# SyncE's table reads in a routed expert loop: one register load per tile instead of two, and the table made earlier

## The edit

The code of a tile is read once into one of eight registers, and both the W1 slice and the rows of the tile are addressed from it. All eight are loaded ahead of the first load of rows, and in the loop the register is loaded between the step's W1 issue and its issue of rows, with the W1 issue now first. The small product that makes the code row moves on TensorE from behind the fifth block's `rows_y` to behind its first product `w1(4)`, with another PSUM bank, and VectorE's part (`tables`, before `expert_table`) moves ahead of `block_stats(3)`; TensorE waits for the row before the fifth block's second product.

```diff
--- before.py
+++ after.py
@@ -323,7 +323,7 @@
         ps_xs = [bank[2], bank[3]]
         ps_up = [bank[4], bank[0]]
         ps_dn = [bank[5], bank[1]]
-        ps_code = bank[2]
+        ps_code = ps_2[3]
 
         x_dram = x.rearrange("b t d -> (b t) d").rearrange("(g p j) d -> g p j d", p=P, j=CH)
         out_dram = out.rearrange("b t d -> (b t) d").rearrange("(g p j) d -> g p j d", p=P, j=CH)
@@ -391,16 +391,18 @@
             sp.dma_start(down_w[:, :], down_dram).then_inc(down_in, 16)
 
 
+            codes = [None] * XRING
+
             def expert_weights(t):
                 if t >= URING:
                     sp.wait_ge(up_done, t - URING + 1)
-                e = (tile_code(sp, t) & (E - 1)) * H
+                e = (codes[t % XRING] & (E - 1)) * H
                 sp.dma_start(up_t[:, t % URING, :], up_dram[:, bass.ds(e, H)]).then_inc(upw_ld[t % URING], 16)
 
             def sorted_tile(t):
                 if t >= XRING:
                     sp.wait_ge(xsT_ready, t - XRING + 1)
-                row = (tile_code(sp, t) >> 3) * P
+                row = (codes[t % XRING] >> 3) * P
                 sp.dma_start(xs_in[:, t % XRING, :], xs_dram[bass.ds(row, P), :]).then_inc(xs_ld[t % XRING], 16)
 
             def load_group(g):
@@ -413,17 +415,21 @@
 
             sp.wait_ge(coderow_ready, 1)
             for t in range(URING):
+                codes[t] = tile_code(sp, t)
                 expert_weights(t)
+            for t in range(URING, XRING):
+                codes[t] = tile_code(sp, t)
             sp.wait_ge(sorted_out, 16 * NT)
             sp.wait_ge(carry_ready, 4)
             for t in range(XRING):
                 sorted_tile(t)
 
             for s in range(NTILE + CH):
-                if s + XRING < NTILE:
-                    sorted_tile(s + XRING)
                 if s + URING < NTILE:
                     expert_weights(s + URING)
+                if s + XRING < NTILE:
+                    codes[s % XRING] = tile_code(sp, s + XRING)
+                    sorted_tile(s + XRING)
                 g, r = divmod(s - LOAD_AT, CH)
                 if r == 0 and 0 <= g < LAST:
                     load_group(g)
@@ -992,7 +998,7 @@
                                             op0=ALU.is_equal, op1=ALU.mult))
                 V.tensor_reduce(code_col[:], code[:].rearrange("p n e -> p (n e)"), AX_X, ALU.add).then_inc(code_ready, 1)
 
-            def expert_table():
+            def tables():
                 dve.wait_ge(coderow_done, 1)
                 V.tensor_scalar(code_row[:], ps_code[0:1, 0:NTILE], float(E * (NTILE - 1)), None,
                                 ALU.add).then_inc(coderow_ready, 1)
@@ -1039,11 +1045,11 @@
             block_sum(3)
             block_stats(2)
             tile_order()
+            tables()
             block_stats(3)
             block_sum(4)
             block_sum(5)
             block_stats(4)
-            expert_table()
             block_sum(6)
             block_sum(7)
             copy_xs(0)
@@ -1243,15 +1249,16 @@
             inputs(7)
             carried(5)
             w1(4)
+            pe.wait_ge(code_ready, 1)
+            pe.wait_ge(y_ready, 4)
+            mm(ps_code[0:1, 0:NTILE], code_col[:, 0:1], ident[:, 0:NTILE], start=True, stop=True).then_inc(coderow_done, 1)
             rows_y(3)
             carried(6)
+            pe.wait_ge(coderow_ready, 1)
             w2(4)
             w1(5)
             carried(7)
             rows_y(4)
-            pe.wait_ge(code_ready, 1)
-            pe.wait_ge(outT_ready, NBLK - 1)
-            mm(ps_code[0:1, 0:NTILE], code_col[:, 0:1], ident[:, 0:NTILE], start=True, stop=True).then_inc(coderow_done, 1)
             w2(5)
             w1(6)
             rows_y(5)
```

## The computation

```python
xn = _layernorm(x)                       # 4096 tokens, D = 128

# recurrent branch: input products, a complex scan over time, output products
u  = einsum('btd,edh->ebth', xn, W_in) + b_in
h  = associative_scan(combine, (lam, gamma * (u[0] + i u[1])), axis=1)
o  = (h.real @ W_mid[0] + b_mid[0]) - (h.imag @ W_mid[1] + b_mid[1]) + u[2]
y  = gelu(o @ w1_w + w1_b) @ w2_w + w2_b + o
s  = layernorm(y) * ln_g + ln_b

# expert branch: the expert of a token is the argmax of its logits
one_hot = one_hot(argmax(xn @ Wg + bg), 8)
h   = gelu_tanh(einsum('td,edh->eth', xn, W1))
ffn = einsum('etd,te->td', einsum('eth,ehd->etd', h, W2), one_hot)

out = x + s * silu(ffn)
```

## Baseline

| | |
|---|---|
| median of 3 runs | 219.03 us (218.34 to 220.22) |
| the profiled execution's own time, and its span | 221.65 us, 219.9 us |
| busy: TensorE matmul / VectorE / ScalarE / GpSimd | 77% / 52% / 41% / 49% |
| code column ready on VectorE | 87.2 us |
| code row written | 100.1 us |
| first W1 issue, first issue of rows | 101.4 us, 106.1 us |
| first tile transpose on TensorE | 108.3 us |
| first and last start of a tile's first product | 110.3 us, 205.6 us |
| TensorE matmul busy in 125 to 150, 150 to 175, 175 to 200 us | 22.9, 19.8, 19.9 of 25 us |
| DMA engines' busy share in the same stretches | 0.58, 0.63, 0.67 |
| granted TensorE clock in the same stretches | 1.00, 1.00, 1.00 |
| SyncE's waits for scattered gates ahead of gate loads | 7.4 us in 4 waits |

### Profiler output for the unedited kernel

The page is one execution under the profiler, slowest core; times in us unless marked ns, Lnnn a source line. Parts: engine busy times, 40 slices in busy tenths (PEclk is TensorE's granted clock), DMA queues, the critical chain, the costliest instruction groups (busy, mean ns, idle before and its releaser), DMA issues.

```text
span 219.9 us, 4076 instructions
## 1 busy us (share of the span) xinstructions
PE 169.9 (77%) x1089; PEld 140.7 (64%) x1089; DVE 114.1 (52%) x397; ACT 90.8 (41%) x200; POOL 108.1 (49%) x176
## 2 busy tenths in 40 slices
PE   0299999999999922997296999888787778789900
PEld 0289989886356710653196998778676767679900
DVE  3976764999998018226154231334444444444652
ACT  3889841000753010347042364555444444446400
POOL 6899880487777776030004456443424242334540
PEclk9999958999999975599769799999999999999985
DMA  6999900011111110002524555556666666678324
GB/s 184 358 261 184 355 21 0 12 49 49 48 45 58 49 61 25 0 0 84 143 54 136 159 158 172 173 157 169 183 180 176 199 193 186 191 213 253 127 71 140
DMA packets 26438, 29.02 MB, mean 132 GB/s; under 512 B 3488, under 2 KB 18210, under 8 KB 26288
## 3 DMA queue, kind: packets, MB, share of 16 engines
q1 hardware_dynamic: 23440, 24.03, 39.3%
q0 software_dynamic: 2272, 4.27, 5.5%
q10 hardware_dynamic: 704, 0.46, 0.7%
HBM read 19.75 MB, written 9.45 MB: 133 GB/s over the span
## 4 chain that ended last, share of the span: by engine, by line
PE 61%; issue 10%; another core or an unknown queue 8%; POOL 5%; DMA 5%; DVE 4%; ACT 3%; SPq 2%; POOLq 0%; DVEq 0%
PE bank L1279 19%; PE bank L1292 14%; PE bank L1086 4%; PE bank L1087 4%; PE bank L1088 4%; PE bank L1202 3%; PE bank L1186 2%; PE bank L1209 2%; PE bank L1268 2%; PE bank L1104 2%; PE bank L1103 2%; POOL xn L501 1%; PE bank L1219 1%; SPq L358 1%
## 5 line engine op out<-in xcount | busy, mean ns | idle before, releaser
L587 POOL DMA_INDIRECT gate_rows<-rot,token x39 | 38.6, 989 | 74.0 <-DVE rot L1018 67.5
L1279 PE MATMUL bank<-xsT,up_t 128*128 128x128 f32 x312 | 45.4, 291 | 14.3 <-issue 12.4
L1279 PEld LDWEIGHTS bank<-xsT,up_t 128*128 128x128 f32 x312 | 40.0, 201 | 19.8 <-issue 17.9
L1292 PE MATMUL bank<-down_w,hT 128*128 x312 | 42.4, 280 | 0.2 <-issue 0.2
L572 POOL DMA_INDIRECT sorted_rows<-xn,slot x32 | 33.7, 1054 | 17.2 <-issue 9.5
L1292 PEld LDWEIGHTS bank<-down_w,hT 128*128 128x128 f32 x312 | 38.7, 195 | 0.8 <-issue 0.6
L1018 DVE SCALAR_TENSOR_TENSOR rot<-th,bank 128x128 f32<-128x128 f32 x39 | 11.2, 287 | 53.4 <-ACT th L744 40.8
L741 ACT ACTIVATE hT<-bank 128x512 f32<-128x512 f32 x39 | 23.3, 597 | 36.9 <-PE bank L1279 33.6
L676 ACT ACTIVATE blk<-bank,obias 128x512 f32<-128x512 f32 x8 | 5.4, 685 | 29.8 <-PE bank L1186 18.6
L744 ACT ACTIVATE th<-bank 128x128 f32<-128x128 f32 x39 | 10.8, 277 | 15.1 <-PE bank L1292 9.7
L1268 PE MATMUL bank<-ident,xs_in 128*128 128x128 f32 x39 | 11.3, 291 | 5.8 <-DMA xs_in<-sorted_rows 5.8
(11 more groups left out here) (213 smaller groups left out, 319.9 us busy)
## 6 DMA issues: line engine op xcount, KB each, us to landing
up_t<-w_dram SPq DMA_DIRECT2D x39, 256.0 KB
xs_in<-sorted_rows SPq DMA_DIRECT2D x39, 66.0 KB, 2.2
sorted_rows<-fill SPq DMA_DIRECT2D x4, 594.0 KB, 10.1
x_sb<-x_dram SPq DMA_DIRECT2D x8, 256.0 KB, 4.4
down_w<-w_dram SPq DMA_DIRECT2D x1, 2048.0 KB, 13.0
xn<-gate_rows SPq DMA_DIRECT2D x7, 256.0 KB, 3.6
out_dram<-x_sb SPq DMA_DIRECT2D x7, 256.0 KB
gate_rows<-rot,token POOLq DMA_INDIRECT x39
```

The lines of the kernel that those rows point to most:

```text
L587: G.indirect_dma_start(out=gate_dram, out_offset=bass.IndirectOffsetOnAxis(ap=token[:, t:t + 1], axis=0), in_=gate[:, t % GRING, :], in_of ...
L1279: last = mm(ps_up[t % 2][:, c * P:(c + 1) * P], up_t[:, t % URING, c * P:(c + 1) * P], xsT[:, t % 2, :], start=True, stop=True)
L1292: last = mm(dst, hT[:, t % RING, c * P:(c + 1) * P], down_w[:, bass.ds(e + c * D, D)], start=(c == 0), stop=(c == HC - 1))
```

## Forecast, written ahead of the run

SyncE, not TensorE, was taken to pace the tile loop, issuing W1 slices late. 219.0 - 5.4 (ahead of the loop) - 15.2 (loop) + 1.5 (given back) = 199.9 us; predicted 200.0 us, range 195.5 to 207.0.

## On the chip

Faster: a run takes 9.5% less time than it did.

The changed kernel takes 199.83 us (median of 10 runs, 197.72 to 201.26), the kernel before 219.92 us beside it (10 runs, 218.34 to 222.55): the ratio is 0.905, with an interval of 0.900 to 0.910. Both profiled executions are among the longer ones, 221.65 and 201.42 us by their own time, so the profiles are compared with each other.

A forecast was written before the change was run, and what follows sets the result against it.

The forecast's parts named there:

- 5.4 us ahead of the tile loop: Ahead of the loop: code row ready at 91 us, first rows issued about 98.5, TensorE's first tile transpose near 103, not 108.3.
- 15.2 us in it: In the tile loop: one register load fewer per tile, 2.05 us a tile for 38 tiles against 2.45.
- 1.5 us given back: In the loop: some lateness remains with busier DMA engines, and SyncE waits longer for scattered gates; 1.5 us lost.
- The share of the register load in SyncE's step: SyncE's loop queue: load and what hangs on it take roughly 0.8 of each 1.15 us; one fewer brings about 1.5 us.
- then TensorE or the transfers set the pace: Tile loop after the change: TensorE's 1.9 us or the transfers, no longer SyncE, set the pace; 2.05 us a tile.
- The way to the other side: Transfers hold the loop's pace, late gate loads stall VectorE, the row wait stalls blocks: 221.5 us; slower given 0.02.

## Review

### Why the prediction was right, and the steps in which it was off

The prediction was 200.0 us, made of 5.4 us ahead of the tile loop, 15.2 us in it and 1.5 us given back. The kernel went from 219.9 to 199.8 us (ratio 0.905, 0.900 to 0.910).

**The main cause is the register load that SyncE no longer does for each tile.** Before, SyncE did two a tile and needed 2.31 us from one W1 issue to the next, where TensorE needs 1.90 us for a tile. With the W1 slices issued that late, TensorE waited 12.4 us in the loop, and in 25 of the 35 tiles from the fifth on its first product started 0.35 to 0.65 us after the last packet of the tile's own slice. With one load SyncE's step is 1.74 us and the loop takes 2.15 us a tile instead of 2.49, which over 38 tiles is 12.8 us. Some 3 us of these come with the early table, as told below; the other 9.5 us or so, from 2.40 to 2.15 us a tile, come with the load. With SyncE's part of the change alone the kernel took 205.1 us against 218.7. With the whole change but a second, redundant load per tile it took 212.4 us against 218.7, the loop was back at 2.40 us a tile and the step at 2.30 us. The order of the two issues shows no share in it: with two loads a tile the loop takes 2.40 us a tile in either order.

**The second cause is the early table.** With it alone the kernel took 209.7 us against 218.7. In the profiles the code row is written at 89.16 instead of 100.12 us, the rows are in place before TensorE comes to them, and the 5.4 us for which it had waited are gone. From the start of the fifth block's first product to the tile loop's first product it takes 15.8 us instead of 22.1. The prediction had 5.4 us for this stretch, and 6.2 us were measured. That is the right mechanism and nearly the right size. With the table alone the gain was 9.0 us in all, in the main for the reason that follows.

**A term was missing: the head of the loop.** The prediction counted only the idle time itself. After that idle time TensorE also ran at the lower of its two clocks: the granted clock was 0.81 in the 9 us ahead of the loop and 0.77 in its first 15 us, and the first product of tile 0 took 2.02 us, where it takes 1.06 at the full clock. After the change the clock is 1.00 in both stretches. The fall to the lower level before the change agrees with the Trainium skill, page "TensorE: Matmul & The Clock Gate", section "What's actually happening", where the default state is throttled and activity releases the throttle; the granted clock went from 1.00 to 0.50 while TensorE stood idle, and was back at 1.00 by 114 us, with TensorE at work. About half of the low stretch in the first 15 us is a second one, from 120.3 to 123.7 us, behind the wait of 1.98 us for the fifth tile's W1 slice. The early table also gives SyncE a start on TensorE, which counts in a loop that SyncE paces: with the table alone the first 16 tiles took 2.18 us each instead of 2.37, so 3 us lay there, all of it before the fifth tile. Half of it, 1.5 us, lies between the first products of tiles 0 and 2, which ran at the lower clock before. The other half lies in front of the fifth tile's first product, for which TensorE stood idle 1.98 us before and 0.45 us with the table alone; that is the lead.

**The share of the register load in SyncE's step was too large.** The prediction put 0.8 us of each 1.15 us down to it and expected a step of 1.5 us. In the changed kernel the two intervals of a step are 1.14 us with a load between the issues and 0.60 us without. So the load costs 0.54 us there, and the step fell by 0.57 us. The Trainium skill gives about 600 ns as the floor of a `tensor_load`, on the page "DMA: Bandwidth & Descriptors", section "Latency and other measured facts"; the 0.54 to 0.57 us of these traces come close to it, a little below.

**The step "then TensorE or the transfers set the pace" was wrong.** SyncE still held the loop back in its last part, and the loop took 2.15 us a tile where 2.05 were forecast. In a kernel with no register load in the loop (its later tiles therefore work on other tiles' data) the loop fell further, from 2.15 to 1.96 us a tile, the time to 195.0 us, and SyncE waited 28.4 us for TensorE instead of 2.9. That kernel moved the same number and size of transfers, and its DMA engines were busy to 0.83 from 160 to 175 us without any wait of TensorE, so transfers at the changed kernel's rate (0.75 from 161 to 181 us, where the prediction had 0.85) were hardly the limit. What the 1.74 us step leaves too little room for, as I read it, are the gate loads, the stores and their waits, which stand in SyncE's program between the tiles: 8.7 us of waits for scattered gates alone, after 7.4 before. From tile 28 to tile 36 the changed kernel takes 2.42 us a tile, with five first products that start 0.42 to 0.58 us behind their W1 slice, and the one without a load takes 1.90. Ahead of tile 28 it is 2.18 against 2.06 us; the W1 slices land at least 1.7 us early there, and whether the load or the other data and addresses of that kernel make this difference is open.

**Why the sum still came out:** the loop was forecast to give 15.2 us and to give 1.5 us back, 13.7 us net, and it gave 12.8 us. Of the 12.8 us about 3 were the head of the loop, which the prediction did not have, so the saved load itself gave nearer to 10. One error made up for the other, and that the total came within 0.2 us of the measured one is luck. The stretch ahead of the loop gave 6.2 us for 5.4. A further 1.4 us in the pair of profiles lies before the fifth block, where the two programs are the same. The start of that block's first product varied between 84.7 and 88.3 us over the profiles, so this says nothing on the change.

**The way to the other side did not come about.** VectorE's waits for gate loads in the loop fell from 4.0 to 2.5 us, and TensorE's wait for the row did not delay the blocks: the row was written at 89.16 us, and the second product that follows it started at 92.03. The risk was real, though. The two waits of VectorE for gate loads, 1.16 and 1.31 us, stand right in front of late copies, for which TensorE waited 0.70 and 1.18 us. When VectorE's gate operation was put one step later to free the copies of rows from waiting behind it, VectorE waited 11.9 us for gate loads and the ratio to the kernel before was 0.917 (0.906 to 0.929), not better than the change's 0.905. So the 6.3 us for which TensorE now waits on VectorE's copies cannot be had by that exchange alone. The other late copies were only followed back to late activations on ScalarE, and what delays those is open.

### What to carry to other kernels

A queue engine that addresses its transfers from registers has a step time like any other engine: read it as the interval between its issues, and compare it with the time that the busiest engine needs for the same unit of work. A wait of TensorE that the profile puts down to "issue", and that here ended some 0.5 us behind the last packet of a transfer in most tiles, points to that queue. A value that two addresses share is worth one load. Loads placed ahead of the loop have a price of their own: with eight of them ahead of the first rows, SyncE took 7.6 us from the code row to the first issue of rows, where it took 5.9 with five.

### What the runs showed of the hardware

A register load from on-chip memory on SyncE, with the instructions that hang on it, costs 0.54 to 0.57 us of its queue's time, more than the 0.33 us of the DMA issue that it serves. Taking one out of every step moved the loop from 2.40 to 2.15 us a tile, and taking the second one out, with other data, to 1.96, where TensorE's own pace is 1.90. An idle time of 5.4 us in front of the loop cost about 1.5 us more through the clock: the first products of tiles 0 and 2 start 3.58 us apart in the kernel before, at a granted clock of 0.50 for the most part, and 2.08 us apart at 1.00 in the changed one.
